# Projecting v of the first batch into a free bank, with a second buffer for k's stacks and a moved clearing

### What is the reference?

```python
def attention(x, wq, wk, wv, wo):          # x (8, 256, 512), 32 heads of 16
    q, k, v = x @ wq, x @ wk, x @ wv       # each (8, 256, 32, 16)
    q, k = rotary(q), rotary(k)
    scores = causal_mask(q @ k.T / sqrt(16))
    return softmax(scores) @ v @ wo

x = x + attention(layernorm(x), wq, wk, wv, wo)
x = x + swiglu_int4(layernorm(x), ...)       # 1792 hidden units
x = x + taylor_and_swiglu(layernorm(x), ...) # six powers, 1248 hidden units
x = x + top2_lora(layernorm(x), ...)         # 8 experts of rank 16
```

### Which lines change?

In the prologue TensorE gets a list of its own. v is projected right after k, into `OU` ("values"), and the place of `proj.1.2` in the rotation of the two banks is only handed on; ScalarE copies v from `OU`. k's stacks of the first batch go to a new buffer `STKK`, and ScalarE writes all stacks before it copies q's transposes. The clearing of `KTT[:, 1]` moves from VectorE's first instruction to GpSimd, behind the addition for k, with the waits on it moved to its later users. ScalarE begins with a small copy of `half` into `nmx`, ahead of its wait for the weights.

```diff
@@ -113,6 +113,7 @@
         RB = at("aRB", [P, TPB, HH, HD], 138)
         RAK = at("aRAK", [P, TPB, HH, HD], 148)
         RBK = at("aRBK", [P, TPB, HH, HD], 150)
+        STKK = at("aSTKK", [P, TPB, HH, 4, HD], 158, F32R)
         V = at("aV", [P, 2, TPB, HH, 32], 140)
         PR = at("aPR", [P, 3, D], 148)
         OT = at("aOT", [P, 2, S], 154)
@@ -147,7 +148,7 @@
         ou_full, ou_free = sem("ou_full"), sem("ou_free")
         tl_full, tl_free = sem("tl_full"), sem("tl_free")
         s_mx, s_rden, s_rr, s_hi, s_lo = sem("s_mx"), sem("s_rden"), sem("s_rr"), sem("s_hi"), sem("s_lo")
-        s_ka, s_ath = sem("s_ka"), sem("s_ath")
+        s_ka, s_ath, s_values = sem("s_ka"), sem("s_ath"), sem("s_values")
         SC, TP, FR, OU = PB[0:3], PB[3:5], PB[5:7], PB[7]
 
 
@@ -197,10 +198,15 @@
             stack.1.1.0 stack.1.1.1 turn.1.1.0.0 turn.1.1.0.1 turn.1.1.1.0 turn.1.1.1.1
             next-score.0 next-score.1 next-score.2 next-rope.0.0
         """)
+        TENSOR_PROLOGUE = steps("""
+            xt.0 xt.1 proj.1.0.0 proj.1.0.1 proj.1.1.0 proj.1.1.1 values.0 values.1
+            turn.1.0.0.0 turn.1.0.0.1 turn.1.0.1.0 turn.1.0.1.1 proj.1.2.0 turn.1.1.0.0 turn.1.1.0.1
+            turn.1.1.1.0 turn.1.1.1.1 next-proj.0.0.0 next-score.0 next-score.1 next-score.2 next-proj.0.0.1
+        """)
         SCALAR_PROLOGUE = steps("""
             high.0.0.2 xt.0 high.0.2.4 xt.1 high.1.0.4 high.2.0.4 const
-            stack.1.0.0 stack.1.0.1 turn.1.0.0.0 turn.1.0.0.1 turn.1.0.1.0 turn.1.0.1.1
-            stack.1.1.0 stack.1.1.1 turn.1.1.0.0 vals.1 turn.1.1.0.1 turn.1.1.1.0 turn.1.1.1.1
+            stack.1.0.0 stack.1.0.1 stack.1.1.0 stack.1.1.1 turn.1.0.0.0 turn.1.0.0.1 turn.1.0.1.0 turn.1.0.1.1
+            vals.1 turn.1.1.0.0 turn.1.1.0.1 turn.1.1.1.0 turn.1.1.1.1
             next-score.0 next-score.1 next-score.2
         """)
         HIGH_LATE = {("at", 0): (0, 2), ("at", 1): (2, 4)}
@@ -208,6 +214,9 @@
 
         def rope_buffers(b, f, w):
             return (RAK, RBK) if isinstance(b, int) and b == -1 and (f, w) == (1, 1) else (RA, RB)
+
+        def stack_buffer(b, f, w):
+            return STKK if isinstance(b, int) and b == -1 and (f, w) == (1, 1) else STK
 
         def ahead(step):
 
@@ -305,10 +314,15 @@
                     fr_wait_read(pool, b, ("proj", *a))
                     ra, rb = rope_buffers(b, *a)
                     nc.gpsimd.tensor_tensor(ra[:, :, :, :], ra[:, :, :, :], rb[:, :, :, :], ALU.add).then_inc(s_rr, 1)
+                    if isinstance(b, int) and b == -1 and a == (1, 1):
+                        nc.gpsimd.memset(KTT[:, 1, :, :, :].bitcast(U32), 0).then_inc(s_zero, 1)
 
             run(pool, GPSIMD_STEPS, do, beside)
 
         def scalar(act, beside):
+            act.wait_ge(s_half, 1)
+            nc.scalar.copy(nmx[:, 0, 0:TPB], half[:, :])
+
             def high(w, k0, k1):
                 act.wait_ge(s_w[w], 16)
                 nc.scalar.copy(WH[:, w, k0:k1, :], WRAW[w][:, k0:k1, :]).then_inc(s_whi, k1 - k0)
@@ -330,7 +344,8 @@
                     f, w, t = a
 
                     act.wait_ge(s_rr, b * 4 + (2 * f + w + 3))
-                    dst = STK[:, t, :, 0:2, :] if w == 0 else STK[:, t, :, 0:4:2, :]
+                    stk = stack_buffer(b, f, w)
+                    dst = stk[:, t, :, 0:2, :] if w == 0 else stk[:, t, :, 0:4:2, :]
                     ra, _ = rope_buffers(b, f, w)
                     nc.scalar.copy(dst, ra[:, t, :, :].unsqueeze(2).to_broadcast([P, HH, 2, HD])).then_inc(s_hi, 1)
                 elif kind == "turn":
@@ -344,16 +359,21 @@
                                        bank[:, :].rearrange("p (a n) -> p a n", a=4)).then_inc(fr_free[fr(use)], 1)
                     else:
                         if isinstance(b, int) and b == -1 and (t, g) == (0, 0):
+                            act.wait_ge(s_zero, 1)
+                        if isinstance(b, int) and b == 0 and f == 0 and (t, g) == (0, 0):
                             act.wait_ge(s_zero, 3)
                         nc.scalar.copy(KTT[0:64, 1 - f, 4 * g:4 * g + 4, 0, cols],
                                        bank[0:64, :].rearrange("p (a n) -> p a n", a=4)).then_inc(s_ka, 1)
                 elif kind == "vals":
                     use = ("proj", a[0], 2)
                     fr_wait_full(act, b, use)
+                    bank = FR[fr(use)]
                     if isinstance(b, int) and b == -1:
-                        act.wait_ge(s_zero, 3)
+                        act.wait_ge(s_zero, 2)
+                        act.wait_ge(s_values, 1)
+                        bank = OU
                     nc.scalar.copy(V[:, 1 - a[0], :, :, 0:HD],
-                                   FR[fr(use)][:, :].rearrange("p (t h d) -> p t h d", t=TPB, h=HH)
+                                   bank[:, :].rearrange("p (t h d) -> p t h d", t=TPB, h=HH)
                                    ).then_inc(fr_free[fr(use)], 1)
                 elif kind == "score":
                     n, = a
@@ -382,8 +402,6 @@
             run(act, SCALAR_STEPS, do, beside, SCALAR_PROLOGUE, (high, HIGH_LATE))
 
         def vector(dve, beside):
-            nc.vector.memset(KTT[:, 1, :, :, :].bitcast(U32), 0).then_inc(s_zero, 1)
-
             def do(b, kind, *a):
                 if kind == "low":
                     low(*a)
@@ -437,10 +455,11 @@
                 elif kind == "stack":
                     f, w, t = a
                     dve.wait_ge(s_hi, b * 8 + (4 * f + 2 * w + t + 5))
-                    dst = STK[:, t, :, 2:4, :] if w == 0 else STK[:, t, :, 1:4:2, :]
+                    stk = stack_buffer(b, f, w)
+                    dst = stk[:, t, :, 2:4, :] if w == 0 else stk[:, t, :, 1:4:2, :]
                     ra, _ = rope_buffers(b, f, w)
                     nc.vector.tensor_tensor(dst, ra[:, t, :, :].unsqueeze(2).to_broadcast([P, HH, 2, HD]),
-                                            STK[:, t, :, 0:1, :].bitcast(F32).to_broadcast([P, HH, 2, HD]),
+                                            stk[:, t, :, 0:1, :].bitcast(F32).to_broadcast([P, HH, 2, HD]),
                                             ALU.subtract).then_inc(s_lo, 1)
                 elif kind == "turn" and a[1] == 1:
                     f, w, t, g = a
@@ -512,6 +531,20 @@
                         ins = nc.tensor.transpose(FR[fr(use)][:, k * P:(k + 1) * P],
                                                   XN[:, t, k * P:(k + 1) * P], ident[:, :])
                     ins.then_inc(fr_full[fr(use)], 1)
+                elif kind == "values":
+                    t, = a
+                    for k in range(KT):
+                        if t == 0:
+                            pe.wait_ge(s_wlo, KT * 2 + k + 1)
+                        ins = three_pass(nc, OU[:, t * 256:(t + 1) * 256],
+                                         (XTH[:, k, t * P:(t + 1) * P], XTL[:, k, t * P:(t + 1) * P]),
+                                         (WH[:, 2, k, 0:256], WL[:, 2, k, 0:256]), k == 0, k == KT - 1)
+                    if t == 1:
+                        ins.then_inc(s_values, 1)
+                elif kind == "proj" and first and a == (1, 2, 0):
+
+                    fr_wait_turn(pe, b, ("proj", 1, 2))
+                    pe.sem_inc(fr_full[fr(("proj", 1, 2))], 1)
                 elif kind == "proj":
                     f, w, t = a
                     use = ("proj", f, w)
@@ -539,7 +572,7 @@
                         c = g * 8 + 2 * p
                         ins = nc.tensor.transpose(
                             FR[fr(use)][:, p * P:(p + 1) * P].bitcast(F32R),
-                            STK[:, t, c:c + 2, :, :].rearrange("p h a d -> p (h a d)"), ident_r[:, :])
+                            stack_buffer(b, f, w)[:, t, c:c + 2, :, :].rearrange("p h a d -> p (h a d)"), ident_r[:, :])
                     ins.then_inc(fr_full[fr(use)], 1)
                 elif kind == "score":
                     n, = a
@@ -549,8 +582,8 @@
                     if n % 12 == 0:
                         for g in range(2):
                             fr_wait_read(pe, b if hf else b - 1, ("turn", 1 - hf, 1, 1, g))
-                        if isinstance(b, int) and b == 0 and n == 0:
-                            pe.wait_ge(s_zero, 3)
+                        if isinstance(b, int) and b == 0:
+                            pe.wait_ge(s_zero, 2 if n == 0 else 3)
                     pe.wait_ge(sc_free[j], b * 8 + (u + 1))
                     if j == 0:
                         nc.tensor.matmul(bank[:, :].rearrange("p (h n) -> p h n", h=4), identb[:, :],
@@ -624,7 +657,7 @@
                     if part == 1:
                         ins.then_inc(tl_full, 1)
 
-            run(pe, TENSOR_STEPS, do, beside)
+            run(pe, TENSOR_STEPS, do, beside, TENSOR_PROLOGUE)
 
         def tail_free(pe):
             pe.wait_ge(tl_free, 4 * B)
```

### What does the profiler show before the change?

One profiled execution on the slowest core, in us unless ns is written; L12 is line 12 of the kernel. 1 busy time (PEld: TensorE's weight loads), 2 busy tenths in 40 slices (PEclk: granted clock), 3 DMA queues, 4 the chain that ended last, 5 costly groups with the idle time before them and its releaser, 6 DMA issues.

```text
span 1388.4 us, 22306 instructions
## 1 busy us (share of the span) xinstructions
PE 1331.0 (96%) x8176; PEld 1106.1 (80%) x8176; DVE 898.9 (65%) x1646; ACT 745.4 (54%) x1514; POOL 352.9 (25%) x262
## 2 busy tenths in 40 slices
PE   5999999999999978999999999999999999999996
PEld 5788888888888856788788787787888888888885
DVE  6978888887888887765766877767522232223445
ACT  4777686777767686656656766642211221223332
POOL 2010100001010105666766776511110120110000
PEclk9999999999999999999999999999999999999998
DMA  4110000000000013100200300010010010000001
GB/s 157 54 40 1 1 0 0 0 0 0 0 0 0 1 48 119 34 1 31 92 1 31 120 26 0 17 45 23 23 46 0 6 63 0 24 0 0 31 31 61
DMA packets 15496, 39.24 MB, mean 28 GB/s; under 512 B 2241, under 2 KB 2625, under 8 KB 14913
## 3 DMA queue, kind: packets, MB, share of 16 engines
q1 hardware_dynamic: 15424, 38.30, 8.2%
HBM read 34.10 MB, written 4.19 MB: 28 GB/s over the span
## 4 chain that ended last, share of the span: by engine, by line
PE 80%; DVE 12%; ACT 3%; issue 2%; POOL 1%; DMA 0%; DVEq 0%; POOLq 0%; ACTq 0%
PE PB L63 17%; PE PB L65 17%; PE PB L64 17%; PE PB L1479 6%; PE PB L1481 6%; PE PB L577 5%; PE PB L540 2%; PE PB L565 2%; PE PB L594 2%; DVE anmx L457 1%; DVE tT L1120 1%; DVE taKTT L449 1%; DVE X L1137 1%; PE PB L1351 1%; DVE taPT L463 1%
## 5 line engine op out<-in xcount | busy, mean ns | idle before, releaser
L1120 DVE SCALAR_TENSOR_TENSOR tT<-PB,tsgu,tT 128x512 f32<-128x512 f32 x224 | 157.8, 746 | 100.8 <-PE PB L1481 92.8
L843 POOL TENSOR_TENSOR tT<-tT 128x512 f32<-128x512 f32 x112 | 172.3, 1538 | 141.3 <-DVE tT L1120 141.3
L932 ACT ACTIVATE tT<-PB,tsgu 128x512 f32<-128x512 f32 x224 | 141.8, 685 | 113.6 <-PE PB L1481 108.1
L365 ACT ACTIVATE taPR<-PB,anmx 128x128 f32<-128x128 f32 (+1 forms) x512 | 174.1, 428 | 35.4 <-DVE anmx L457 33.0
L1479 PE MATMUL PB<-tXTH,tQ 128*128 128x512 f32 x448 | 176.7, 395 | 9.7 <-DVE tT L1120 7.1
L1481 PE MATMUL PB<-tXTL,tQ 128*128 128x512 f32 x448 | 174.6, 390 | 0.0
L1315 DVE TENSOR_TENSOR tHF<-PB,tSG 128x512 f32<-128x512 f32 x40 | 27.7, 692 | 180.8 <-PE PB L65 180.8
L307 POOL TENSOR_TENSOR taRA<-taRA,taRB 128x512 f32<-128x512 f32 x31 | 39.7, 1281 | 396.1 <-DVE taRB L433 396.1
L457 DVE TENSOR_REDUCE anmx<-PB 128x2 f32<-128x512 f32 (+1 forms) x192 | 128.4, 685 | 16.0 <-PE PB L560 9.0
L63 PE MATMUL PB<-tXTH,tGUH 128*128 128x512 f32 x320 | 125.2, 391 | 0.0
L65 PE MATMUL PB<-tXTH,tGUL 128*128 128x512 f32 x320 | 124.6, 389 | 0.0
(11 more groups left out here) (175 smaller groups left out, 3181.2 us busy)
## 6 DMA issues: line engine op xcount, KB each, us to landing
tRGI<-in_gu SPq DMA_DIRECT2D x14, 512.0 KB, 4.8
tRG<-in_gu SPq DMA_DIRECT2D x10, 512.0 KB, 3.5
X<-in_x SPq DMA_DIRECT2D x8, 512.0 KB, 3.5
X<-in_wqkvo SPq DMA_DIRECT2D x4, 1024.0 KB, 6.5
out<-X SPq DMA_DIRECT2D x8, 512.0 KB, 2.8
tRDI<-in_d SPq DMA_DIRECT2D x14, 256.0 KB, 2.9
tSC<-in_sd SPq DMA_DIRECT2D x14, 256.0 KB, 4.1
tRD<-in_d SPq DMA_DIRECT2D x10, 256.0 KB, 3.3
```

The costliest lines, as they stand in the source:

```text
L365: ins = nc.scalar.activation(PR[:, j, h * w:(h + 1) * w], SC[j][:, h * w:(h + 1) * w], ACT.Exp, bias=nmx[:, j, h:h + 1])
L843: nc.gpsimd.tensor_tensor(t[:, 0, :], t[:, 0, :], t[:, 1, :], ALU.add).then_inc(self.s_sum, 1)
L932: nc.scalar.activation(self.T[:, m % 4, p, :], PB[k][:, :], ACT.Identity, scale=self.sgu[:, c:c + 1]).then_inc(self.s_ta, 1)
L1120: nc.vector.scalar_tensor_tensor(t, PB[k][:, :], self.sgu[:, c:c + 1], t, ALU.mult, ALU.add).then_inc(self.s_tv, 1)
```

### How fast was the old version?

| | |
|---|---|
| median of 3 runs | 1392.43 us (1390.3 to 1392.74) |
| profiled execution | 1390.16 us, its span 1388.4 us |
| TensorE matmul (PE) busy | 1331.0 us, 96% |
| VectorE (DVE) busy | 898.9 us, 65% |
| ScalarE (ACT) busy | 745.4 us, 54% |
| GpSimd (POOL) busy | 352.9 us, 25% |
| chain that ended last | PE 80%, DVE 12%, ACT 3%, issue 2%, POOL 1% |

### Did it help?

The kernel needs nearly the same time, 0.16% less.

The changed kernel takes 1388.58 us (median of 21 runs, 1387.28 to 1389.81). The kernel before takes 1390.65 us (median of 21 runs, 1387.69 to 1392.94); the three runs known beforehand, whose median is 1392.43 us, are among the 21. The ratio is 0.9984, 95% interval 0.9979 to 0.9990: 2.1 us or 0.16% faster. The profiled execution takes 1388.33 us, its span is 1386.5 us against 1388.4 us.

The account below looks back on a forecast made before the run. TensorE is busy for 96% of the span but waits for other engines in the first batch's prologue, where the change acts. Sum: 1.2 + 4.7 - 1.6 = 4.3 us sooner; predicted 1387.6 us, range 1385.0 to 1390.3.

Parts of the forecast that it names:

- The opening: First batch's prologue: table load off the path, VectorE rid of the clearing; first projection, rotations and stacks about 1.2 us sooner.
- The middle: Prologue, v directly after k's projection in TensorE's idle time, k's stacks not waiting for q's transposes: 4.7 us go.
- The clearing on GpSimd: Prologue, after the k addition: 3.5 us where GpSimd has nothing to do for some 15 us; priced at 0.
- The clock: q's next projection and scores: after short transposes, some 17 to 19 matmuls run slow at 0.09 us each; 1.6 us given back.
- Behind the prologue "nothing changes": After the prologue: TensorE is dense, so the shift should reach the end.
- that median's place at the upper end of its runs: Whole kernel: the median before lies at the upper end of three runs, which adds a little to the gain.
- The fear that VectorE's late weight work would swallow the lead: First batch's scores: VectorE's and ScalarE's late weight work binds, moved clearing slows stacks; stays at 1393 us; within 0.2%: 0.18.

### Why the gain came, and why it was half of what was forecast

**The main cause.** The gain of 2.1 us (1390.65 to 1388.58 us) comes from projecting v of the first batch right behind k. With v's projection put back at its old place and all else kept the kernel took 1390.7 us, 1.0002 of the time before (0.9994 to 1.0011): in the median nothing was left, and the trace kept 0.5 us at the load of the third batch. This part of the mechanism was forecast rightly. v's matmuls fill time in which TensorE had waited for q's stacks, and k's transposes no longer wait for v's copy, which ended at 31.23 us. q's next projection begins at 28.89 instead of 33.88 us. Of these 5.0 us, 2.4 us are lost to TensorE's clock and 0.4 us to a gap on VectorE, and 2.2 us reach the load of the third batch (52.75 against 54.91 us).

**The opening, forecast at 1.2 us, gave 0.7 us.** This step had the wrong path. The forecast let the whole table load of 1.28 us drop out, for the first projection and for the rotations behind it alike. The load does begin at 0.74 us instead of 7.11 us, and the projection's first matmul comes 1.1 us sooner (10.38 against 11.48 us). But q's rotation stands behind VectorE's low parts of the weights, these behind ScalarE's later casts, and those behind ScalarE's copy of the first transposed x, which follows from the statistics of x. For that copy ScalarE had already waited 0.22 us in the kernel before, so the load was not on this path. What moved it was the clearing: the statistics begin when x lands, at 4.29 us instead of 5.06 us, and q's rotation begins at 17.30 instead of 17.99 us. The load's new place only kept it from coming onto this path: the copy now begins at 8.96 us, and with the load still ahead of the first weight cast (7.04 us, 1.05 us long) ScalarE would be free for it at about 9.4 us, by an estimate from these rows (7.04 + 1.28 + 1.05 us), so that some 0.3 us of the 0.7 us would remain. With the clearing and the table load put back where they were the rotation was at 17.99 us again, and the whole took 1389.05 us. Neither of the two was undone alone.

**The middle, forecast at 4.7 us, gave 4.3 us** (5.0 - 0.7). That v's projection would cost no time of its own held: it ended at 21.3 us, before the first low stack was ready for q's transposes at 21.9 us. The second buffer for k's stacks is part of this: with a single buffer, and k's stacks written after the copies of q's transposes, k's first transposes began at 26.28 instead of 24.98 us, and the kernel took 1390.13 us. So the losses from undoing each part can't be added: without the early v (2.1 us) or without the buffer (1.5 us) most of the gain is gone, because the early v needs k's stacks to be ready.

**The clearing on GpSimd, forecast at 0, costs 0.** It runs from 21.23 to 24.74 us, and VectorE's stacks of k take 1.28 us beside it and 1.28 us without it.

**The clock, forecast at 1.6 us, took 2.4 us.** This is the step that failed in size, and the largest miss of the sum. The forecast took over the number of matmuls that had run slow before, 17 to 19, at 0.09 us each. In the kernel before, v's matmuls stepped by 0.21 us from 25.5 to 29.2 us, some 3.7 us. Now TensorE has eight short groups of transposes between 21.3 and 28.9 us, and when the next projection comes the step stays at 0.21 us from 28.9 until 34.3 us, 5.4 us; in it lie the 12 matmuls of the projection's first half, the seven of the scores and two of the second half. These are 21, not far from the forecast's number; but the three widest of the scores, with 512 columns, lose about 0.2 us each (0.43 us instead of 0.24 us), and the projection's first matmul 0.2 us as well (0.58 us instead of 0.39 us). The first half lost 1.2 us, the scores 1.0 us and the rest 0.1 us. The granted clock from 30 to 35 us is 0.57, against 1.00 before. With matmuls without use added in the gaps it stayed at 1.00, and the stretch from the projection to the rotation behind it fell from 6.75 to 4.35 us, which is the 4.36 us of the kernel before. 0.57 is a mixture of the two levels 1.2 and 2.4 GHz: but for one step of 0.18 us at the change, the steps show only 0.21 and 0.12 us. The Trainium skill, "TensorE: Matmul & The Clock Gate", Part 1, says that the throttled state is the default and activity releases it. This trace agrees: the step was 0.21 us behind the sparse transposes and fell to 0.12 us at 34.4 us, while TensorE worked without a gap.

**Behind the prologue "nothing changes" was nearly right.** The forecast carried the lead to the end without loss. VectorE's two steps of the next statistics stand 0.51 us apart instead of 0.08 us in every kernel with the changed opening, which takes 0.43 us; the cause of the gap stays open. The rest is passed on: 2.2 us are still there at the first weight load of the next phase (483.17 against 485.36 us). From there to the end the traces of all six kernels take between 903.0 and 904.5 us, a spread that could not be explained here, so the medians stand for the end.

**The number.** The forecast was 1387.6 us and the result 1388.58 us. The sum behind it was 4.3 us, against 2.1 us measured: 0.5 us too much for the opening, 0.4 us for the middle, 0.8 us too little for the clock and 0.4 us for the gap. That the level came out only 1 us off is in part luck. The forecast stood on a median of three runs, 1392.43 us, that lay 1.8 us above the median of 21, and took off 4.3 us and some 0.5 us more for that median's place at the upper end of its runs. Taken off 1390.65 us, the sum of 4.3 us alone would have given 1386.3 us, 2.2 us below the result: a starting point that was too high and a gain that was too large cancelled in part. The chance of 0.80 for a gain of over 0.2% was too high; a gain of 0.16% fell into the band that had been given 0.18. The fear that VectorE's late weight work would swallow the lead didn't come true: with the clock kept up the load of the third batch moved by a further 1.85 us.

### What carries over to other kernels?

Work that is moved off a critical path may have been what brought TensorE to its upper clock. Price the move by what would now run at the slow step in its place, each matmul at its own width: here the widest matmuls of the scores lost 0.2 us each, and most of the projection's 0.1 us. To see how much of a lead survives, compare two milestones, one ahead of the disturbed stretch and one behind it. When an engine's wait is removed, look for its next step in order and what that one waits for, before the whole wait is booked as gain. Work that was followed by a wait, as the table load was on the way to the rotation, gives nothing there when it is taken out.

### What did the runs show of the hardware?

Matmuls that nobody reads paid for themselves: 35 of them in the gaps around the groups of transposes (0.4 to 1.0 us each) kept the clock at 1.00, and the load of the third batch came at 50.90 instead of 52.75 us, although q's next projection began 0.57 us later for them.

The first table load of ScalarE cost just its own 1.28 us: in the kernel before it began at 7.11 us and the cast behind it at 8.40 us. The Trainium skill, "ScalarE: Activation LUTs", "What ACT_TABLE_LOAD costs", has the same 1283 ns, and a drain of about 1380 ns beside it for a switch to another set; at this first load the trace shows no drain.

A gap of 0.51 us between two short instructions of VectorE, 0.08 us in the kernel before, came and went with the edits of the opening, some 40 us earlier: the clearing as VectorE's first instruction and ScalarE's early copy. The two were never tried apart. The profile shows nothing that VectorE waited for in the gap, and it stays open.
